# More tiles of a graph layer's sum as float32r halves, with the counts loaded in fifths

## The edit

Layer 1 is handled as layer 2 is, except for its first batch (g = 25), which stays whole: 60 of its 100 tiles are float32r halves, and in layer 2 it is 80 of 100. The halves of layer 1 are made from the three parts by `halve`, a fifth at a time, once batch 25 has used the parts of that fifth. A batch's counts are loaded and released in fifths, through six slots, where they were halves in three slots. ScalarE copies the even units and VectorE the odd ones; the copies stand at other places among their other work. The ring of float32r copies still has three slots. The part of `find_bad` that waits for TensorE moves behind the first copies of layer 1, into its loop. The diff, cut to its core:

```diff
     BLOCK = -(-COLUMNS // 4) * 4
     PIECE_AT = [0, 7, 14, 28, 40]
     WORDS = TILES * DENSE // 2
-    QUARTERS = [0, 24, 50, 74, TILES]
-    HALF = TILES // 2
-    SLOTS = 3
+    FIFTHS = 5
+    FIFTH = TILES // FIFTHS
+    GROUP_OF = FIFTH // T
+    SLOTS = 6
+    ALL = LAYERS * BATCHES
+    LAST = (LAYERS - 1) * BATCHES
     WIDE = DENSE + 1
     SPREAD_RING = 3
-    WHOLE = [0, 1, 4, 8, 10, 12, 15, 18, 19, 22]
-    SPLIT = [b for b in range(BATCHES) if b not in WHOLE]
-    UNITS_OF = [[b for b in SPLIT if QUARTERS[q] <= b * T < QUARTERS[q + 1]] for q in range(4)]
-    TILES_OF = [[t for t in range(QUARTERS[q], QUARTERS[q + 1]) if t // T in WHOLE] for q in range(4)]
-    assert all(b * T + T <= QUARTERS[q + 1] for q in range(4) for b in UNITS_OF[q])
+    SPLIT_OF = [0, 3, 4]
...
+        def is_split(layer, b):
+
+            return b % GROUP_OF < SPLIT_OF[layer]
+
...
+        def units_of(g):
+
+            return SPLIT_OF[g // BATCHES] if BATCHES < g < ALL else 0
+
...
         def slot_at(n):
 
-            return [BLOCK, BLOCK + HALF * DENSE, 0][n % SLOTS]
-
...
+            def give_rows(g):
+
+                if g < LAST:
+                    make_rows(g)
+                    store_parts(act, g)
+                else:
+                    make_std(g)
+
+            def give_nodes(g):
+
+                store_nodes(act, g)
+                if LAST <= g + 2 < ALL:
+                    load_x(act, g + 2)
+
+            spread_act(BATCHES + 1, 0, 3)
+            for g in range(BATCHES, ALL):
+
+                h = g + 1
+                m = units_of(h)
+                if g % BATCHES == 0:
+                    spread_act(h, 3, 2 * m + 2)
+                    keep_acc(g)
+                    keep_h(g)
+                    load_h(act, g + 2)
+                    spread_act(h, 2 * m + 2, FIFTHS * m)
+                    spread_act(h + 1, 0, 1)
+                    load_attr(act, g + 2)
+                    give_rows(g)
+                    give_nodes(g)
+                    spread_act(h + 1, 1, 3)
+                    continue
                 keep_acc(g)
-                if g == LAST - 1:
-                    spread_act(LAST, [0, 2])
-                keep_h(g)
-                load_h(act, g + 2)
-                load_attr(act, g + 2)
-                make_rows(g)
-                store_parts(act, g)
-                store_nodes(act, g)
-                if g + 2 >= LAST:
-                    load_x(act, g + 2)
-            spread_act(LAST, [4, 6, 8, 10, 12, 14])
-            spread_act(LAST + 1, [0, 2])
-
-            for g in range(LAST, ALL):
-
-                if g == LAST:
-                    spread_act(g + 1, [4, 6, 8])
-                keep_acc(g)
-                if g > LAST:
-                    spread_act(g + 1, [4])
+                spread_act(h, 3, 5)
                 keep_h(g)
                 if g + 2 < ALL:
                     load_h(act, g + 2)
-                if g > LAST:
-                    spread_act(g + 1, [6, 8])
-                spread_act(g + 1, [10])
-                if g == LAST:
-                    spread_act(g + 1, [12, 14])
-                    spread_act(g + 2, [0])
-                if g + 2 < ALL:
+                if h % BATCHES == 0 and h < ALL:
+                    spread_act(h, 5, 7)
+                    give_rows(g)
+                    give_nodes(g)
+                    spread_act(h, 7, 3 * m + 2)
                     load_attr(act, g + 2)
-                if g > LAST:
-                    spread_act(g + 1, [12])
-                make_std(g)
-                if g > LAST:
-                    spread_act(g + 1, [14])
-                store_nodes(act, g)
-                if g + 2 < ALL:
-                    load_x(act, g + 2)
-                spread_act(g + 2, [2] if g == LAST else [0, 2])
+                    spread_act(h, 3 * m + 2, FIFTHS * m)
+                else:
+                    spread_act(h, 5, 3 * m + 2)
+                    if g + 2 < ALL:
+                        load_attr(act, g + 2)
+                    spread_act(h, 3 * m + 2, 3 * m + 4)
+                    give_rows(g)
+                    spread_act(h, 3 * m + 4, FIFTHS * m)
+                    give_nodes(g)
+                spread_act(h + 1, 0, 3)
...
+            def halve(q):
+
+                dve.wait_ge(block_used, q + 1)
+                order = [2, 1, 0]
+                three = [[parts[0:L, 1, (q * GROUP_OF + r) * T:(q * GROUP_OF + r + 1) * T, k, :] for k in range(PARTS)]
+                         for r in range(3)]
+                for r in order:
+                    step(nc.vector.tensor_tensor(sums[0:L, r, :, :], three[r][0], three[r][1], ALU.add))
+                for r in order:
+                    dve.wait_ge(dve_step, steps[0] - 2)
+                    step(nc.vector.tensor_tensor(sums[0:L, r, :, :], sums[0:L, r, :, :], three[r][2], ALU.add))
+                dve.wait_ge(dve_step, steps[0])
+                for r in order:
+                    step(nc.vector.tensor_copy(halves_of(1, q * GROUP_OF + r)[:, :, 0, :], sums[0:L, r, :, :]))
+                for r in order:
+                    dve.wait_ge(dve_step, steps[0] - 2)
+                    step(nc.vector.tensor_tensor(halves_of(1, q * GROUP_OF + r)[:, :, 1, :], sums[0:L, r, :, :],
+                                                 halves_of(1, q * GROUP_OF + r)[:, :, 0, :], ALU.subtract))
+                dve.wait_ge(dve_step, steps[0])
+                nc.vector.engine_nop().then_inc(halved, 1)
+
             dve.wait_ge(applied, BATCHES)
             dve.wait_ge(counts_stored[0], (BATCHES + 1) // 2 * DMA)
             nc.vector.memset(spread[:, :, :, DENSE:WIDE].bitcast(fp32), 0.0).then_inc(spread_cleared, 1)
-            for g in range(BATCHES, LAST - 1):
-                make_far_masks(g + 2)
-                make_nodes(g)
-            spread_dve(LAST, [1])
-            make_far_masks(LAST + 1)
-            make_nodes(LAST - 1)
-            spread_dve(LAST, [3, 5, 7, 9, 11, 13])
-            spread_dve(LAST + 1, [1])
-            for g in range(LAST, ALL):
-
-                spread_dve(g + 1, [3, 5, 7] if g == LAST else [3])
+            dve.wait_ge(parts_stored[1], BATCHES * 2 * DMA)
+            for q in range(FIFTHS):
+                halve(q)
+            spread_dve(BATCHES + 1, 0, 2)
+            for g in range(BATCHES, ALL):
+
+                h = g + 1
+                m = units_of(h)
+                if g % BATCHES == 0:
+                    spread_dve(h, 3, 2 * m + 2)
+                    if g == BATCHES:
+                        find_bad()
+                    make_far_masks(g + 2)
+                    spread_dve(h, 2 * m + 2, FIFTHS * m)
+                    spread_dve(h + 1, 0, 2)
+                    make_nodes(g)
+                    continue
+                nodes_at = 7 if h % BATCHES == 0 else 3 * m + 2
+                spread_dve(h, 3, 5)
                 if g + 2 < ALL:
                     make_far_masks(g + 2)
-                spread_dve(g + 1, [9, 11, 13] if g == LAST else [5, 7, 9, 11, 13])
-                if g == LAST:
-                    spread_dve(g + 2, [1])
+                spread_dve(h, 5, nodes_at)
                 make_nodes(g)
-                if g > LAST:
-                    spread_dve(g + 2, [1])
+                spread_dve(h, nodes_at, FIFTHS * m)
+                spread_dve(h + 1, 0, 2)
...
             def apply_split(g, i):
 
-                b = SPLIT[i]
-                u = (g - LAST) * len(SPLIT) + i
+                layer = g // BATCHES
+                b = batch_of(g, i)
+                u = unit_at(g, i)
                 if i == 0:
                     apply_start(g)
-                if g == LAST and b == BATCHES - 1:
-                    pe.wait_ge(parts_ready, g)
-                if i % 2:
-                    pe.wait_ge(dve_spread, (g - LAST) * (len(SPLIT) // 2) + i // 2 + 1)
-                else:
-                    pe.wait_ge(act_spread, (g - LAST) * ((len(SPLIT) + 1) // 2) + i // 2 + 1)
+                if g == BATCHES + 1 and i % units_of(g) == 0:
+                    pe.wait_ge(halved, i // units_of(g) + 1)
+                pe.wait_ge(dve_spread if i % 2 else act_spread, spreads_to(g, i))
+                rows = halves_of(layer, b)
                 for j in range(T):
-                    last = nc.tensor.matmul(acc_ps(g, slice(0, WIDE)), halves[0:L, i, j, :, :].rearrange("p k d -> p (k d)"),
+                    last = nc.tensor.matmul(acc_ps(g, slice(0, WIDE)), rows[:, j, :, :].rearrange("p k d -> p (k d)"),
                                             spread[0:L, u % SPREAD_RING, j, :], start=(i == 0 and j == 0), stop=False)
                 last.then_inc(spread_used, 1)
...
             for g in range(BATCHES, ALL):
-                for q in range(4):
-                    if g >= LAST:
-                        tiles, units = TILES_OF[q], UNITS_OF[q]
-                        for i, b in enumerate(units):
-                            apply_split(g, SPLIT.index(b))
```

(151 more changed lines are left out.)

27 lines of the change are left out of this document (14 added, 13 removed).

## The program it belongs to

```python
def conv(h, W, b):
    m = concatenate([h[dst], h[src], edge_attr], axis=1) @ W + b
    return segment_sum(m, dst, num_segments=12500)
h = relu(conv(x, W1, b1))
h = relu(conv(h, W2, b2))
return layernorm(x + conv(h, W3, b3))
```

## Where the time went without the edit

| | |
|---|---|
| time, median of 3 | 2837.05 us (2836.85 to 2837.15) |
| profiled execution | 2837.66 us, its span 2835.8 us |
| mean granted clock | 0.985 |
| PE busy | 2680.3 us (95%) |
| DVE busy | 1724.7 us (61%) |
| ACT busy | 1567.2 us (55%) |
| POOL busy | 1624.4 us (57%) |
| PE's share of the chain that ended last | 86% |

### Profiler output for the unedited kernel

The page is one execution under the profiler, slowest core; times in us unless marked ns, Lnnn a source line. Parts: engine busy times, 40 slices in busy tenths (PEclk is TensorE's granted clock), DMA queues, the critical chain, the costliest instruction groups (busy, mean ns, idle before and its releaser), DMA issues.

```text
span 2835.8 us, 56920 instructions
## 1 busy us (share of the span) xinstructions
PE 2680.3 (95%) x21643; PEld 1690.4 (60%) x21643; DVE 1724.7 (61%) x4026; ACT 1567.2 (55%) x2535; POOL 1624.4 (57%) x1391
## 2 busy tenths in 40 slices
PE   1599999999999999999989999999998899999998
PEld 0155555555555555555656666666666666666666
DVE  7999999999999999999412111111113444444443
ACT  5699898998989989989200000000003444444444
POOL 5355344353453544535277666666644777777775
PEclk9699999999999999999999999999999999999999
DMA  4543434435344343353656666666655666666663
GB/s 94 132 137 112 176 110 144 143 110 179 108 130 159 109 168 119 113 176 110 228 195 221 207 215 214 223 218 218 220 204 185 217 227 226 241 232 223 237 239 108
DMA packets 224957, 498.04 MB, mean 176 GB/s; under 512 B 150353, under 2 KB 186183, under 8 KB 208688
## 3 DMA queue, kind: packets, MB, share of 16 engines
q1 hardware_dynamic: 120196, 277.89, 27.9%
q10 hardware_dynamic: 57404, 146.14, 13.8%
q0 software_dynamic: 47088, 70.34, 10.0%
HBM read 347.58 MB, written 146.61 MB: 174 GB/s over the span
## 4 chain that ended last, share of the span: by engine, by line
PE 86%; DVE 6%; POOL 3%; ACT 2%; issue 2%; DMA 1%; SPq 0%; ACTq 0%; POOLq 0%; DVEq 0%
PE ps L1461 32%; PE ps L1490 18%; PE ps L1431 14%; PE ps L1477 7%; PE ps L1558 3%; PE ps L1519 3%; PE ps L1509 3%; POOL far_rows L788 3%; PE ps L1559 2%; PE ps L1523 2%; PE ps L1544 1%; ACT spread L917 1%; PE ps L1533 1%; ACT blocks L850 1%; DVE is_key L1131 1%
## 5 line engine op out<-in xcount | busy, mean ns | idle before, releaser
L788 POOL DMA_INDIRECT far_rows<-parts,far_src x1350 | 1570.7, 1163 | 1157.1 <-DMA far_src<-in_src 570.3
L1461 PE MATMUL ps<-blocks,parts 125*128 125x375 fp8e4 x6000 | 1351.4, 325 | 4.1 <-ACT blocks L850 2.4
L850 ACT ACTIVATE blocks<-ps 128x505 fp8e4<-128x505 f32 x1875 | 1118.0, 759 | 129.3 <-PE ps L1431 126.5
L1461 PEld LDWEIGHTS ps<-blocks,parts 125*128 125x128 bf16 x6000 | 557.6, 99 | 406.4 <-issue 52.5
L1431 PE MATMUL ps<-is_key,is_low 128*128 128x505 bf16 x1875 | 701.6, 384 | 31.8 <-DMA w_own<-in_L_gnn_W 14.0
L1131 DVE TENSOR_SCALAR is_key<-from_one,parts 128x500 bf16<-128x500 f16 x1875 | 596.4, 351 | 2.0 <-PE ps L1431 1.2
L1490 PE MATMUL ps<-blocks,parts 125*64 125x375 fp8e4 x6000 | 565.8, 327 | 0.0
L1490 PEld LDWEIGHTS ps<-blocks,parts 125*64 125x64 bf16 x6000 | 309.0, 110 | 244.5 <-issue 154.0
L917 ACT CAST spread<-blocks 125x1500 fp32r<-125x1500 fp8e4 x200 | 285.9, 1442 | 266.4 <-PE ps L1477 165.6
L1477 PE MATMUL ps<-spread,halves 125*128 125x376 f32 x1500 | 365.5, 366 | 28.8 <-ACT spread L917 22.4
L1371 DVE CAST spread<-blocks 125x1500 fp32r<-125x1500 fp8e4 x175 | 167.1, 956 | 329.7 <-PE ps L1477 329.7
(11 more groups left out here) (136 smaller groups left out, 1447.7 us busy)
## 6 DMA issues: line engine op xcount, KB each, us to landing
blocks<-counts SPq DMA_DIRECT2D x100, 2343.8 KB
counts<-blocks ACTq DMA_DIRECT2D x25, 4687.5 KB, 14.6
far_rows<-parts,far_src POOLq DMA_INDIRECT x1350
attr_stage<-in_edge_attr SPq DMA_DIRECT2D x125, 88.0 KB
h_rows<-rows ACTq DMA_DIRECT2D x49, 128.0 KB
own_sb<-attr_sums ACTq DMA_DIRECT2D x49, 95.7 KB
parts<-parts SPq DMA_DIRECT2D x1, 4200.0 KB
parts<-parts SPq DMA_DIRECT2D x24, 168.0 KB
```

What stands on the lines that cost most here:

```text
L788: nc.gpsimd.indirect_dma_start(far_rows[:, g % 2, j, :], None, parts_d[layer], bass.IndirectOffsetOnAxis(ap=far_src[:, g % BATCHES, j:j + ...
L850: nc.scalar.activation(blocks[:, b % 2, :, n * W:(n + 1) * W], build[:, c % BUILD, 0:COLS].rearrange("p (t w) -> p t w", w=W), ACT.Copy, s ...
L1461: nc.tensor.matmul(acc_ps(g), parts[0:L, layer % 2, whole_tile(layer, t), 0:2, :].rearrange("p k d -> p (k d)"), moving, start=(t == 0 and ...
```

## Measured

New time over old: 0.9895, so faster.

| | before | changed |
|---|---|---|
| median time | 2836.95 us (2836.69 to 2837.15, 4 runs) | 2806.98 us (2802.54 to 2811.58, 4 runs) |
| ratio | 1 | 0.9895 (0.9875 to 0.9914) |
| profiled execution | 2837.66 us | 2811.58 us, span 2809.7 us |

The account below looks back on a forecast made before the run. TensorE was taken to set the pace of layers 1 and 2. From 2837 us: 56 less for layer 1's tiles, 8 more for halving, 7 more for ring waits, 3 less for layer 2, giving 2793 us (2768 to 2822).

Parts of the forecast that it names:

- Layer 1, forecast 56 us less for the tiles and 7 us back for waits: Layer 1: 24 batches at 2.33 us less each, 56 us; a short ring of three units costs 0.3 us a batch.
- The halving, forecast 8 us more, once: Start of layer 1: TensorE waits for halving the last fifth after batch 25 and the copies behind it, about 8 us.
- Layer 2, forecast 3 us less: Layer 2: a gain of only 3 us, as GpSimd has no room and VectorE's masks and nodes make TensorE wait more.
- the 20 further tiles: Layer 2: 20 more tiles as halves at 39 ns each would give 0.8 us a batch, 20 us in all.
- The gathers, forecast as the bound of layer 2 at 27.4 us: GpSimd in layer 2: 18 gathers take 26.7 us beside seven VectorE copies a batch; ten copies would bring about 27.4 us.
- a lead of some 24 us: Layer 2: the lead of one buffer, some 24 us, alone hides the longer gathers at first.
- the forecast's own two rows: GpSimd's 18 gathers before the change: 24.4 us in layer 1, 26.7 us in layer 2, the difference ascribed to VectorE's copies.
- The way to a slower kernel: Ring runs dry at VectorE's masks or nodes: 2.5 us more in 24 batches, 1 us in 25, no layer 2 gain; 2874 us.

## Afterwards

### Why the prediction was right in sign and size, and where it was wrong

The forecast was 2793 us (2768 to 2822), and 2806.98 us was measured: faster, as forecast, but by 30 us instead of 44.

**The main cause.** Layer 1's batches with 60 of 100 tiles as float32r halves take 27.1 us where they took 29.0. Over 24 batches that is 46.5 us less, in the profiles before and after, of which layer 2 gives 22 us back. With layer 1 put back to whole tiles, and all else as changed, the kernel took 2855.47 us, 48.5 us more than the changed kernel.

**Layer 1, forecast 56 us less for the tiles and 7 us back for waits: 49 net.** Right in mechanism and nearly in size, 46.5 us. The 56 us came from layer 2 of the kernel before, with its wait of 0.8 us a batch in them, and 0.3 us a batch were added: 1.1 us in all. TensorE waits 23.2 us for VectorE's copies in the stretch from 1500 to 2000 us, in 18 batches, 1.3 us each. These copies stand behind the chain of small operations by which VectorE finishes the nodes of the batch before. Removing this wait alone, by putting that chain behind all copies, gave 11 us in the layer, because waits for gathered rows replaced it. Only with half the gathers left out as well did TensorE run at 25.59 us a batch.

**The halving, forecast 8 us more, once.** Near in size: TensorE waits 4.3 us for the first copy behind the halving, and the first batch of layer 1 ends 6.0 us later than in the kernel with layer 1 left whole. Against the kernel before it ends only 2.7 us later, since the rest of the change won 3.4 us there, and the border between layers 1 and 2 became 4.6 us shorter (it did so with layer 1 whole too). The forecast had nothing for these 8 us, and no run shows what in the change brought them. That they offset a third of the miss in layer 2 is luck.

**Layer 2, forecast 3 us less.** This is the step that failed: the profile shows 22 us more. The forecast gave the 20 further tiles 0.8 us a batch, 20 us, and let the gathers and longer waits take 17 us of it back, without a working for the waits. The term that was mis-sized is what VectorE's copies cost in their new order. The old kernel made all of VectorE's copies for the next batch before the chain for the nodes. The new one leaves three of ten behind it, and TensorE waits 1.6 us a batch for them and 0.3 us for ScalarE's, where it waited 0.8 us for copies in all. That outweighs the tiles' gain: a batch takes 27.05 instead of 26.73 us, 8 us over the layer. After some of these waits TensorE's clock falls, which the forecast did not have: 12 us more. One wait for gathered rows at the start of the layer is the other 2 us. With only 60 tiles as halves in the new layout and order, as many as before, the 24 batches of layer 2 took 696.3 us against 640.8 before, 55.5 us more, with 2.5 us of waiting a batch. The 20 further tiles then won 33.4 us back, 1.4 us a batch, more than the 0.8 forecast, since the wait became shorter too.

**The gathers, forecast as the bound of layer 2 at 27.4 us, hidden at first by a lead of some 24 us.** The gathers take 27.1 us, near enough, and by luck in part: ten copies at the rate of the forecast's own two rows (24.4 us with none, 26.7 with seven) come to 27.7 us. But the gathers did not bind the changed kernel: with half of them left out its batches stayed at 27.05 us. The time still fell by 17.7 us, to 2789.32 us, where a layer begins and by fewer falls of the clock. The gathers stand nearly level behind VectorE's chain: with the layer norm left out and all gathers kept, TensorE waited 33.0 us for rows in 450 us, and the time was 2817.06 us, no gain at all on the changed kernel's 2806.98 us. With the layer norm and half the gathers both left out the batch was 25.17 us and the time 2728.83 us. The lead was also misread: in layer 2 of the kernel before, a batch's last gather ended 7.0 us before TensorE came to its rows, not 24 us, since layer 2 begins with TensorE waiting for them.

**The way to a slower kernel**, a ring of three that runs dry behind VectorE's masks and nodes, was the right mechanism. For layer 2 it came nearly true: 1.1 us of waits more in each batch, where that sentence had 1 us, and 22 us more in the layer, where it had 25. In layer 1 the waits were 1.3 us a batch in all, where it had 2.5 us more than the old 0.8.

What stays open is why TensorE stopping less makes the gathers dearer, 28.2 instead of 27.1 us a batch. The gathers' durations show where the time goes: in layer 2 of the changed kernel (2200 to 2700 us) 25 of 332 took about 1.5 to 1.8 us, all beside a copy by VectorE, and without the layer norm (2250 to 2700 us) 62 of 288 did. Why they meet the copies at a worse moment was not tested.

### What to carry to other kernels

A rate measured in one stage carries over to another only together with the order of the helpers' work. Ask for each helper which copies stand behind its longest chain of other work, and how many units are ready when that chain begins. An engine that shows no wait in either direction, with a period close to that of the critical one, can be a second limit: before taking a wait away, look at the engine level with it, and test by removing each alone and then both.

### What the runs showed of the hardware

- A gather by indirect DMA takes 0.94 to 0.95 us on GpSimd, but 2.26 to 2.96 us when it starts during VectorE's far mask of 2.50 us, and 1.1 to 1.8 us beside many of VectorE's copies of 0.94 us. Beside the small operations of the layer norm (0.42 us) it takes 0.94 us. In the changed kernel:

```profile
2277.39 2.50 DVE L1238 SCALAR_TENSOR_TENSOR far_masks<-far_dst,from_one 128x2250 fp8e4<-128x2250 int32 x1
...
2277.90 2.96 POOL L837 DMA_INDIRECT far_rows<-parts,far_src  x1 [0.31 <-issue]
```

  The gather ends 0.97 us after the mask, about one undisturbed gather. Those that start 1.2 us into the mask instead of 0.5 us take 2.26 us and end 0.97 us after it too. The Trainium skill ("SBUF — State Buffer", section "Who interferes with whom") describes one port pair shared by VectorE and GpSimd, held for a whole instruction, with the other engine blocked. The rows agree with a block rather than with slower sharing.
- In layer 2 of the kernel before, GpSimd kept step with the batch: the gather that met the mask started 0.51 us into it each time, 26.7 us and 18 gathers apart, over 18 batches, though GpSimd waited for nothing that the profile shows. That meeting the mask is what holds it in step fits this, but no run tests it.
- The same wait of 1.62 us was followed by a fall of TensorE's granted clock in one batch (0.66 over 5 us) and by none in another (1.00). In layer 2 seven of 24 batches had a fall; it cost 1.5 us in most and 3.0 us in the longest, where the granted clock was 0.58 and 0.74 in two stretches of 5 us.
